# Mamba and mixture-of-experts layer: two of eight experts weighted on ScalarE, a lead-in for the first round, an unrolled end and new instruction orders

**Profiler page.** One profiled execution on the slowest core, in us unless ns is written; L12 is line 12 of the kernel. 1 busy time (PEld: TensorE's weight loads), 2 busy tenths in 40 slices (PEclk: granted clock), 3 DMA queues, 4 the chain that ended last, 5 costly groups with the idle time before them and its releaser, 6 DMA issues.

```text
span 1127.9 us, 18760 instructions
## 1 busy us (share of the span) xinstructions
PE 1048.7 (93%) x6152; PEld 759.4 (67%) x6152; DVE 1010.1 (90%) x1037; ACT 911.3 (81%) x1385; POOL 964.3 (86%) x894
## 2 busy tenths in 40 slices
PE   6567689999999999999999999999999999899897
PEld 4245556776777777777777777777677776677564
DVE  3499999999999999999999999999999999999221
ACT  3976678897989989898989989998989988865242
POOL 2468688998999999999999999999999998988533
PEclk9888889999999999999999999999999999999999
DMA  5313131301313131211213131311140313110000
GB/s 142 123 39 131 39 131 40 127 15 39 130 49 131 49 132 48 104 37 55 112 48 130 48 130 48 130 42 60 76 149 19 131 37 133 38 57 1 10 10 10
DMA packets 39761, 84.03 MB, mean 75 GB/s; under 512 B 5744, under 2 KB 30624, under 8 KB 31392
## 3 DMA queue, kind: packets, MB, share of 16 engines
q1 hardware_dynamic: 36848, 83.05, 20.2%
q10 hardware_dynamic: 2864, 0.38, 0.2%
HBM read 78.70 MB, written 4.72 MB: 74 GB/s over the span
## 4 chain that ended last, share of the span: by engine, by line
PE 70%; ACT 11%; DVE 9%; issue 7%; POOL 3%; ACTq 0%; POOLq 0%; DVEq 0%
PE work L1058 18%; PE work L1068 17%; PE y_ps L1010 14%; PE work L932 9%; DVE h L753 5%; ACT dA L641 5%; PE rows L989 4%; PE work L916 2%; DVE rows L743 2%; PE work L942 2%; ACT hid L675 2%; ACT L526 1%; PE work L1031 1%; PE work L979 1%; PE work L1048 1%
## 5 line engine op out<-in xcount | busy, mean ns | idle before, releaser
L425 POOL TENSOR_TENSOR h<-h,c_rows 128x1024 f32<-128x1024 f32 x256 | 603.9, 2369 | 60.9 <-DVE h L753 59.7
L753 DVE TENSOR_TENSOR_SCAN h<-dA,rows 128x1024 f32<-128x1024 f32 x256 | 578.1, 2275 | 0.7
L743 DVE TENSOR_TENSOR rows<-du,rows 128x1024 f32<-128x1024 f32 x256 | 307.2, 1213 | 32.2 <-POOL du L416 22.9
L641 ACT ACTIVATE dA<-delta,a_neg 128x510 f32<-128x510 f32 x512 | 325.9, 709 | 4.8 <-POOL delta L409 3.8
L1010 PEld LDWEIGHTS y_ps<-ident,h 128*128 128x128 f32 x2048 | 247.0, 145 | 47.3 <-issue 29.4
L1010 PE MATMUL y_ps<-ident,h 128*128 128x128 f32 x2048 | 274.4, 279 | 0.3 <-POOL h L425 0.3
L1068 PEld LDWEIGHTS work<-w,hid 128*128 128x128 f32 x2048 | 245.2, 193 | 40.1 <-issue 22.0
L1058 PE MATMUL work<-x2T,w 128*128 128x512 f32 x512 | 254.4, 600 | 7.2 <-ACT hid L675 4.9
L1068 PE MATMUL work<-w,hid 128*128 128x128 f32 x2048 | 252.2, 277 | 6.9 <-ACT hid L675 3.0
L675 ACT ACTIVATE hid<-work 128x512 f32<-128x512 f32 x256 | 148.0, 595 | 77.0 <-PE work L1058 75.7
L465 POOL TENSOR_TENSOR x<-x,weighted 128x512 f32<-128x512 f32 x128 | 163.5, 1277 | 39.2 <-DVE weighted L822 39.1
(11 more groups left out here) (100 smaller groups left out, 831.8 us busy)
## 6 DMA issues: line engine op xcount, KB each, us to landing
c_rows<-c_dram SPq DMA_DIRECT2D x64, 1024.0 KB, 6.6
x_in<-in_x SPq DMA_DIRECT2D x16, 256.0 KB, 2.9
x_again<-in_x SPq DMA_DIRECT2D x16, 256.0 KB, 6.2
out<-x SPq DMA_DIRECT2D x16, 256.0 KB, 2.5
w<-in_w1T SPq DMA_DIRECT2D x1, 1024.0 KB, 6.4
w<-in_w2T SPq DMA_DIRECT2D x1, 1024.0 KB, 8.5
h<-in_conv_w SPq DMA_DIRECT2D x1, 512.0 KB, 5.0
c_dram<-bcd SPq DMA_DIRECT2D x16, 32.0 KB, 1.6
```

What stands on the lines that cost most here:

```text
L425: nc.gpsimd.tensor_tensor(at, at, c_rows[:, n, :].unsqueeze(1).broadcast_to([P, H, T]), ALU.mult).then_inc(c_used, 1)
L641: last = nc.scalar.activation(two_seqs(dA[:, n % RING, half, :])[:, :, 1:], two_seqs(delta[:, half, :])[:, :, 1:], ACT.Exp, scale=a_neg[:, ...
L743: nc.vector.tensor_tensor(rows[:, n % 2], du[:, j.odd], rows[:, n % 2, H - 1, :].unsqueeze(1).broadcast_to([P, H, T]), ALU.mult).then_inc( ...
L753: nc.vector.tensor_tensor_scan(h[:, n % RING].rearrange("p h t -> p (h t)"), dA[:, n % RING].rearrange("p h t -> p (h t)"), rows[:, n % 2] ...
```

**Starting point.**

- median of 3 runs: 1130.36 us (1129.04 to 1131.63)
- the profiled execution: 1129.67 us, span 1127.9 us
- TensorE matmul busy: 1048.7 us (93%), 6152 instructions
- VectorE busy: 1010.1 us (90%), 1037 instructions
- ScalarE busy: 911.3 us (81%), 1385 instructions
- GpSimd busy: 964.3 us (86%), 894 instructions
- VectorE, weighting of an expert, 128x512: 128 of 0.680 us, 85.8 us in all
- chain that ended last: TensorE 70%, ScalarE 11%, VectorE 9%, issue 7%

**Reference program.**

```python
xr = x @ W_in; xi, res = split(xr)
u = silu(causal_conv(xi, conv_w) + conv_b)
dbc = u @ W_x                       # rank 8, then B (16), then C (16)
delta = softplus(dbc[..., :8] @ W_dt + b_dt)
A = -exp(A_log)
h_t = exp(delta_t * A) * h_(t-1) + delta_t * B_t * u_t
y_t = sum_n h_t[:, n] * C_t[n]
x = x + ((y + u * D) * silu(res)) @ W_out        # input of the block: layernorm(x)

scores = xf @ gate_w.T                           # xf = layernorm(x)
cw = softmax of the best two scores, zero for the other experts
for e in range(8):
    y = y + cw[:, e:e + 1] * (silu(xf @ w1[e].T) @ w2[e].T)
x = x + y
```

**Change tried.** Experts 3 and 7 are weighted on ScalarE by four activations of 128x128 each with `cw` as the scale, instead of one 128x512 product on VectorE; `expert_weighted` becomes two semaphores. The first round's steps up to its scan are left out of `round_` (`led`) and stand in a `lead_in` of each engine; there the delta and its product with u, which GpSimd makes elsewhere, are made by VectorE, the gate lies in two banks of `rows`, and ScalarE computes exp of `A_log` after the first round's delta steps instead of ahead of everything. The end (from the last scans of round 14 on) is written out for each engine, and in the last three rounds `MOVED` gives products of the experts banks 0 to 5 (2 to 5 are `rows`). The orders within `round_` change on all engines. ScalarE's order has the exponentials and the SiLUs in fewer, longer groups: the turn switches four times to each. In the diff, cut to its core, the order of ScalarE is whole; those of the others and the written-out ends are of the same kind. `r[k]` is round k.

```diff
--- before.py
+++ after.py
...
+ACT_EXPERTS = (3, 7)
...
-PROJECT_OUT = 1
-TURN_X2 = 1
-SCORE = 1
-HIDDEN = ((0, 1), (0, 1), (1, 0), (0, 0), (1, 0), (0, 1), (0, 0), (1, 0))
-EXPERT = (0, 1, 1, 0, 1, 1, 0, 1)
+PROJECT_OUT = ("project_out", 1)
+TURN_X2 = ("turn_x2", 1)
+SCORE = ("score", 1)
+HIDDEN = ("hidden", ((0, 1), (0, 1), (1, 0), (0, 0), (1, 0), (0, 1), (0, 0), (0, 1)))
+EXPERT = ("expert", (0, 1, 1, 0, 1, 1, 0, 1))
+
+LEAD_GATE = (4, 5)
+MOVED = {("expert", 1, 0): 4, ("expert", 1, 1): 2, ("expert", 1, 2): 0, ("expert", 1, 3): 4, ("expert", 1, 5): 4,
...
-    def __init__(self, at, loop=None):
-        self.at, self.loop = at, loop
+    def __init__(self, at, loop=None, lead=False):
+        self.at, self.loop, self.lead = at, loop, lead
         self.odd = at % 2
+
+    def led(self, ahead=1):
+
+        return self.loop is None and self.at < ahead and not self.lead
...
-    def run(eng, body, stages):
+    def run(eng, body, stages, stop):
         loop_first = stages + 2
-        pairs = (rounds - loop_first) // 2
+        pairs = (min(rounds, stop) - loop_first) // 2
         for i in range(loop_first):
             body(Round(i))
         with eng.Fori(0, pairs) as it:
             body(Round(loop_first, it))
             body(Round(loop_first + 1, it))
-        for i in range(loop_first + 2 * pairs, rounds + stages):
+        for i in range(loop_first + 2 * pairs, stop):
...
+        def weighted_with(on_act):
+            return [e for e in range(E) if (e in ACT_EXPERTS) == bool(on_act)]
+
+        def weighted(e):
+
+            same = weighted_with(e in ACT_EXPERTS)
+            return expert_weighted[e in ACT_EXPERTS], len(same), same.index(e) + 1
+
         def token_bank(k):
-            return work[:, k, :].rearrange("p (b c) -> p b c", b=TB)
+            return bank(k).rearrange("p (b c) -> p b c", b=TB)
+
+        def bank(k):
+
+            return work[:, k, :] if k < 2 else rows[:, (k - 2) // H, (k - 2) % H, :]
+
+        def place(table, j, *at):
+
+            name = table[0], rounds - j.at, *at
+            if j.loop is None and name in MOVED:
+                return MOVED[name]
+            k = table[1]
+            for a in at:
+                k = k[a]
+            return k
...
                 two, three, four, six = (i.later(-k) for k in (2, 3, 4, 6))
+                load_c(four, 2)
+                load_c(three, 0)
                 load_c(four, 3)
+                load_c(three, 1)
                 load_x(i)
-                load_c(three, 0)
                 load_again(four)
-                load_c(three, 1)
-                load_c(three, 2)
                 store_c(two)
                 store_out(six)
...
             first_loads()
-            run(sp, round_, 6)
+            fetch_x(r[2])
+            store_c(lead)
+            for g in range(CGROUPS):
+                load_c(lead, g)
+            run(sp, round_, 6, 18)
+            load_c(r[14], 2)
+            load_c(r[15], 0)
...
-                one, two, three, four, five = (i.later(-k) for k in (1, 2, 3, 4, 5))
+                one, two, three, four = (i.later(-k) for k in (1, 2, 3, 4))
+                outputs(two, 6)
                 inverse_deviation(i, 0)
-                add_expert(five, 6)
-                outputs(two, 1)
-                add_expert(five, 7)
-                outputs(two, 2)
-                routing(four)
-                outputs(two, 3)
-                outputs(two, 4)
-                add_expert(four, 0)
-                outputs(two, 5)
+                outputs(two, 7)
                 add_expert(four, 1)
-                outputs(two, 6)
-                add_expert(four, 2)
-                outputs(two, 7)
                 outputs(two, 8)
                 inverse_deviation(three, 1)
+                add_expert(four, 2)
                 outputs(two, 9)
                 outputs(two, 10)
+                add_soft(one)
                 add_expert(four, 3)
-                add_soft(one)
                 outputs(two, 11)
                 outputs(two, 12)
+                outputs(two, 13)
                 add_expert(four, 4)
                 times_u(one)
-                outputs(two, 13)
+                outputs(two, 14)
                 add_expert(four, 5)
-                outputs(two, 14)
                 gap(three)
                 outputs(two, 15)
+                routing(three)
                 outputs(one, 0)
-
-            run(pool, round_, 5)
+                outputs(one, 1)
+                add_expert(four, 6)
+                outputs(one, 2)
+                outputs(one, 3)
+                add_expert(four, 7)
+                add_expert(three, 0)
+                outputs(one, 4)
+                outputs(one, 5)
+
+            run(pool, round_, 4, 16)
+            outputs(r[14], 6)
+            outputs(r[14], 7)
...
             load(w_bc[:, :, C_ROW:ROWS], W_x[:, RANK + NS:RANK + 2 * NS].rearrange("(h p) n -> p h n", p=P))
-            act.wait_ge(weights_loaded, 16 * LOADS)
-            act.wait_ge(constants_ready, CONSTANTS)
-            nc.scalar.activation(a_neg[:, :, :], a_neg[:, :, :], ACT.Exp).then_inc(a_exp_ready, 1)
-
-            tables = ["silu"]
+            tables = ["none"]
...
+            def weight_expert(j, e):
+                if not there(j):
+                    return
+                act.wait_ge(expert_done, j.count(E, e + 1))
+                if e == ACT_EXPERTS[0]:
+                    act.wait_ge(routing_step, j.count(ROUTING, ROUTING))
+                wait(act, expert_added, j.count(E, e - 1))
+                for b in range(TB):
+                    last = nc.scalar.activation(weighted_parts[:, e % 2, b, :], token_bank(place(EXPERT, j, e))[:, b, :],
+                                                ACT.Copy, scale=cw[:, j.odd, b, e:e + 1])
+                last.then_inc(expert_weighted[1], 1)
...
             def round_(i):
-                one, two, three, four = (i.later(-k) for k in (1, 2, 3, 4))
+                one, two, three, four, five = (i.later(-k) for k in (1, 2, 3, 4, 5))
+                ratio_exp(four)
+                conv_silu(one, 0)
+                skip(two)
+                conv_silu(one, 1)
+                weight_expert(five, 7)
+                hidden(four, 0, 0)
+                hidden(four, 0, 1)
+                copy_y(three)
+                hidden(four, 1, 0)
+                hidden(four, 1, 1)
+                decay(two, 7)
+                decay(two, 8)
+                decay(two, 9)
+                hidden(four, 2, 0)
+                hidden(four, 2, 1)
+                decay(two, 10)
+                decay(two, 11)
+                high(one)
+                copy_bcd(one)
+                decay(two, 12)
+                middle(one)
+                decay(two, 13)
+                low(one)
                 decay(two, 14)
-                low(one)
                 hidden(four, 3, 0)
                 gate_silu(one, 0)
                 soft_parts(one, 0)
@@ -687,15 +849,16 @@
                 hidden(four, 4, 1)
                 soft_parts(one, 1)
                 soft_exponential(one)
+                soft_log(one)
+                weight_expert(four, 3)
                 decay(two, 15)
-                soft_log(one)
                 hidden(four, 5, 0)
                 hidden(four, 5, 1)
+                pre_norm(i)
                 hidden(four, 6, 0)
                 post_norm(three)
+                hidden(four, 6, 1)
                 copy_x2T(three)
-                hidden(four, 6, 1)
-                pre_norm(i)
                 hidden(four, 7, 0)
                 hidden(four, 7, 1)
                 decay(one, 0)
@@ -706,30 +869,107 @@
                 decay(one, 4)
                 decay(one, 5)
                 decay(one, 6)
-                ratio_exp(three)
-                conv_silu(i, 0)
-                conv_silu(i, 1)
-                decay(one, 7)
-                hidden(three, 0, 0)
-                hidden(three, 0, 1)
-                copy_y(two)
-                hidden(three, 1, 0)
-                hidden(three, 1, 1)
-                decay(one, 8)
-                decay(one, 9)
-                decay(one, 10)
-                hidden(three, 2, 0)
-                skip(i)
-                hidden(three, 2, 1)
-                decay(one, 11)
-                high(i)
-                copy_bcd(i)
-                decay(one, 12)
-                decay(one, 13)
-                middle(i)
-
-            act.wait_ge(a_ready, 1)
-            run(act, round_, 4)
+
+            def lead_in():
+                pre_norm(lead)
+                copy_xnT(lead)
+                act.wait_ge(weights_loaded, 16 * LOADS)
+                act.wait_ge(constants_ready, CONSTANTS)
+                for half in range(H):
+                    conv_silu(lead, half)
+                skip(lead)
+                high(lead)
+                copy_bcd(lead)
+                middle(lead)
+                gate_silu(lead, 0)
+                low(lead)
```

(260 more changed lines are left out.)

488 lines of the change are left out of this document (359 added, 129 removed).

**Estimate beforehand.** The prediction took TensorE and VectorE as full in the steady part, with TensorE keeping all its matmuls and ScalarE off the path. From 1130.4 us it took 9 (start), 9 (end) and 3 (middle): 1109 us, between 1095 and 1122.

**Effect.** Run time went down by 1.7%.

The changed kernel takes 1111.17 us in the median (1110.99 to 1112.46) against 1130.7 us for the kernel before on the same chip: a ratio of 0.9831 with a 95% interval of 0.9814 to 0.9848, or 19.5 us less. The profiled execution has a span of 1109.2 us, against 1127.9.

What follows compares the result with a forecast made beforehand.

Steps and rivals of the forecast that it cites:

- The end: From 1040 to 1128 us: six PSUM banks for the experts instead of two cut TensorE's waits; 9 of 15 us idle regained.
- The start: Before the first delta: first round's steps back to back and its delta on the idle VectorE gain 9 us.
- The middle: Steady rounds: VectorE loses 32 weightings, 22 us, but TensorE keeps all its matmuls; perhaps 3 us gained.
- The offload: ScalarE per round: 3.9 us of weighting added, 2.6 us of table loads saved; net 1.3 us against over 5 us idle.
- The way to the other side: ScalarE delivers decays and hidden activations 1 us late in each round, half the ends' gain lost: 1137 us; slower 0.04.

**Why the prediction was right in its sum and wrong in its terms.**

The forecast was 1109 us with 1095 to 1122, as 9 us from the start, 9 us from the end and 3 us from the middle; measured were 1111.17 us. So the time was hit by luck: a term that was too small and two that were too large cancelled.

**The end: forecast 9 us, measured 19.5 us.** This is the main cause of the whole gain. The changed kernel with the old end took 1130.68 us, as much as the kernel before. Its mechanism is the PSUM banks: with the new end, but its products on two banks, the kernel took 1127.03 us, so that 15.9 of the 19.5 us are the banks 2 to 5, which the scans no longer need. (In the order that was written for them; the old order was not run with six banks.) The forecast named this mechanism, counted 15 us in which TensorE stands idle behind 1040 us, and took 9 of them. Of these 15 us only 10.2 lie ahead of the last matmul, and 9.5 of those closed, so the idle time was sized well. What it missed is that TensorE is also late where it counts as busy, and that the new orders would have made the old end worse. The chain of waits of the kernel before in the end:

```profile
1092.95 2.00 PE work L1068 x16
1094.95 1.91 PE work L1058 x4
1096.86 1.83 PE work L1068 x16
1098.71 0.70 DVE weighted L822
1099.41 0.14 issue
1099.55 2.02 PE work L1068 x16
```

and of the changed kernel:

```profile
1069.21 1.78 PE rows L1395 x16
1071.00 0.86 PE work L1385 x2
1071.86 0.79 PE work L1375 x8
1072.65 0.96 PE rows L1385 x2
1073.61 1.78 PE rows L1395 x16
1075.39 1.72 PE rows L1385 x4
```

The 16 matmuls of an expert have 2.00 and 2.02 us in the first and 1.78 in the second; four of a hidden layer have 1.91 us and 1.72. Inside such a group the matmuls start 0.11 us apart in both kernels. What is longer are single steps next to a handover, where a product waits for the reader of its bank: in the trace of the kernel before 37 matmuls behind 1040 us start 0.03 to 0.14 us late without a gap that would count as idle, 3.8 us in all, and the last matmul ahead of each of 14 gaps stands alone to its end, another 2.3 us (the profile models this end). In the changed kernel the two are 0.7 and 0.2 us. The granted clock was 0.99 and more in that stretch, so it is not the clock.

Counted by matmuls at their back-to-back distance (0.11 us for one of 128 columns, 0.43 for 512 columns in float32, 0.22 in bfloat16), TensorE lost 16.6 us after 1040 us in the kernel before and 1.9 us in the changed one, 14.7 us less: 9.5 us of gaps and 5.2 us that the page shows as busy. With the new orders and the old end it lost 20.1. So of the 19.5 us some 3.5 only make good what the new orders would have cost in the old end. The 3.7 us of the end beside the banks (1130.68 against 1127.03) came with the written-out order.

**The start: forecast 9 us, measured 4.7 us.** The kernel without the lead-in took 1115.91 us, 4.7 us more than the changed one. The forecast took its 9 us from the 18.99 us that GpSimd waits ahead of the first delta, as if much of them were idle time. That step failed: in this wait TensorE and ScalarE do the first round's steps, which the changed kernel does too. Its softplus is ready at 32.8 us instead of 38.1, and the delta and its product with u take 2.5 us on VectorE instead of 4.8 on GpSimd; that VectorE does them sooner was forecast rightly. So the first scan starts at 36.7 us, 7.5 us sooner than in the kernel before: 1.8 us as the first convolution starts earlier, 1.7 us of granted clock in it, 1.9 us between it and the end of the softplus, and 2.2 us for the delta. The clock is no merit of the lead-in: with the same lead-in and the old end that convolution ran at the lower level too. Against the new orders without the lead-in the head start is 3.9 us from the second round on, and this is carried through all rounds to the last matmul.

The first 180 us as a whole gained 8.1 us by the count, near the 9 of the forecast, but for another reason than forecast: 3.6 us are the lead-in, 1.7 us the clock, and the rest came with the new orders.

**The middle: forecast 3 us gained, by the traces 4.5 us lost.** With the lead-in and the end undone one at a time they are worth 4.7 and 19.5 us, 24.2 us together, and the whole change gains 19.5. The difference of some 5 us is what the new orders with the offload cost; it is worked out, since no run had both undone. TensorE's count tells where: without the lead-in it lost 78.7 us in the first 180 us where the kernel before lost 83.2, a gain of 4.5, of which 1.7 are the clock in the first convolution; between 180 and 900 us it lost 16.9 where it was 11.9 (16.4 in the changed kernel); and 3.5 us more in the old end. Rounds in the loop are 62.98 us apart, before 62.80. Two further rounds, next to the loop, take 65.5 and 64.8 us where the kernel before needed 63.6 and 62.9. At one place in the turns outside the loop, five times in the trace (at 183, 249, 314, 883 and 949 us), two matmuls start 1.54 to 1.63 us apart instead of 0.43; the kernel before has a gap of the same kind three times (at 192, 258 and 951 us, 1.42 us apart instead of 0.22). The two more are in the two longer rounds: ScalarE's `run(act, round_, 5, 17)` has turns 7 to 14 in its loop, where `run(act, round_, 4)` had 6 to 15. Between 180 and 900 us these gaps make 4.6 us in the changed kernel and 2.4 in the kernel before, about half of what the middle lost; no run had the longer loop back. ScalarE shows how a gap arises. A turn of the loop, then one outside it, ScalarE: start us, us, what, and idle time before with its releaser.

```profile
816.72 1.32 ACT L769 ACTIVATE dA<-delta,a_neg 128x510 f32<-128x510 f32 x2
818.05 1.28 ACT L815 ACT_TABLE_LOAD   x1
819.35 0.60 ACT L815 ACTIVATE hid<-work 128x512 f32<-128x512 f32 x1
```

```profile
880.38 1.32 ACT L769 ACTIVATE dA<-delta,a_neg 128x510 f32<-128x510 f32 x2
882.84 1.28 ACT L815 ACT_TABLE_LOAD   x1 [1.15 <-PE work L1385]
```

In the loop the table load runs at once, while the product for the next SiLU is still being made. Outside it the load stands behind the wait for that product, 1.15 us, and TensorE waits for that SiLU (its rows from 882 us on):

```profile
882.82 1.02 PE L1267 MATMUL work<-xnT,w_in 128*128 128x512 f32 x2
884.79 0.60 PE L1304 MATMUL work<-parts,w_dt 96*128 96x512 bf16 x2 [0.95 <-ACT hid L815]
```

**The offload: forecast as no gain, ScalarE off the path.** That TensorE holds the steady part was right: VectorE lost 4.6 us of 200 and the rounds did not get shorter. The cost on ScalarE was overestimated (8 x 0.366 = 2.9 us per round, or 2.3 by busy time as the pieces overlap, not 3.9), and the return of two table loads per round was sized rightly: eight instead of ten, and ScalarE's busy time stayed at 911 us. But ScalarE is not off the path whatever the order: in the old orders, with ten loads, the offload alone made the kernel slower, 1147.10 us against 1131.14, with rounds 64.3 us apart, as TensorE waited 1.2 us per round for a weighting on ScalarE and up to 0.8 us for SiLUs. In the new orders, undoing it cost 12.5 us with the weightings placed by hand (1123.71 us), and 50 us with one of them two scans too early (1161.25 us). So at the places tried the offload cost 16 us in the old orders and was worth up to 12.5 us in the new ones. Whether the loads saved or the places make that difference, and what it is worth with an order fitted to each, stays open.

**The way to the other side** was 1137 us, by a ScalarE that delivers decays and hidden activations 1 us later in each round. It did not come true in the changed kernel, but it is a real one: the kernel with the offload in the old orders took 1147.10 us in this way.

**What to carry to other kernels.**

Where two engines are both full, taking work from one of them moved nothing by itself here. Look for the stretch in which neither is full, and compare the distance between the starts of the same instructions there with that of the steady part, since 5.2 of the 14.7 us regained in the end had counted as busy. Before a long wait is put down as time to be had, look at what the other engines do in it: the 18.99 us ahead of the first delta were the first round's own steps. Buffers that one phase leaves free are worth giving to the next one: four PSUM banks after the last scans were 15.9 of 19.5 us. Before work is moved to an engine, count its idle time per round and its table loads, and place the moved instruction behind what could run while its input is made.

**What the runs showed that was not expected.**

- One weighting of 0.68 us placed ahead of two scans instead of behind them made the kernel 37.5 us slower (1161.25 against 1123.71 us), and put its rounds 67.1 instead of 63.5 us apart, though no engine's work changed.
- The same ScalarE code places its table load ahead of the wait in the loop and behind it in the turns outside, and each time TensorE loses 1.1 to 1.2 us there.
- A switch of tables costs the 1.28 us of the load and some 0.1 us more, as activations without one between them overlap by that: the load at 818.05 us starts as the decay ahead of it ends, and the next SiLU starts at 819.35 us.
- A lead of 3.9 us at the second round is still 3.9 us at the sixteenth: with the same orders and TensorE full in between, the gain at the start was neither lost nor enlarged.
- The first convolution took 7.1 or 8.8 us by the granted clock in it, in traces of kernels with the same lead-in, and moved the first scan from 36.7 to 38.3 us.
